# Fetching x and adding stored expert rows for six output tiles during the last three block pairs, on 8 cores

## The chip, the cores and the metric

The kernel runs on the eight cores of one Trainium2 chip. Each core runs the same program on its own 2,048 tokens; the cores exchange nothing. The metric is the time of one execution in device microseconds, taken on the slowest core. Engines are named as in the profile: PE (TensorE matmuls), PEld (its weight loads), DVE (VectorE), ACT (ScalarE), POOL (GpSimd) and SP (SyncE, which here only issues transfers). POOL issues the indirect transfers, SP the plain ones; both kinds run on the core's 16 DMA engines.

## The reference

```
xn = layernorm(x)                         # x: 2 x 8192 x 1024, float32
# part 1: a recurrence over time with a 128-wide state
u, sp = xn @ Wi.T + bi, xn @ Ws.T + bs
state = tanh(state @ A.T + u_t @ B.T) + sp_t ;  attn = (state @ C.T) @ Wo.T + bo
# part 2: 8 experts, each token goes to its best 2
logits = xn @ router_weight ; top 2, softmax over the two -> w
gate, up = (xn @ gate_up_proj[e])[0::2], (...)[1::2]      # clipped at 7
act = (up + 1) * gate * sigmoid(1.702 * gate)
down = act @ down_proj[e] + bias ;  ffn = sum of w * down over the two experts
y = x + attn + ffn
```

So every output row is x plus a dense part plus two expert rows. The two expert rows of a token are computed at different times, since the work is sorted by expert.

## The kernel before

A core's 2,048 tokens are 16 tiles of 128. The first stage normalises them, writes the normalised rows to DRAM (`xn_rows`) and sorts the 4,096 pairs of token and expert into 39 blocks of 128 rows (`NB`), by expert; a block holds one expert's rows, and the unfilled rest of an expert's last block is padding. `pos` and `posi` hold, for each token and each of its two choices, the row at which its result will stand.

The middle stage walks over the blocks two at a time, `j` = 0 to 19 (`NPS`; the last pair has one block, number 38). For a pair, POOL gathers the token rows (`xg`), PE transposes them and multiplies them with the gate and up halves of the expert's weights, DVE and ACT turn the sums into `act`, and in the next turn of the loop PE multiplies by the down halves; ACT scales the result into `out`, and SP stores it to `pair_rows` in DRAM. The weights lie in six double chunks (`wall`). POOL issues, in every turn, twelve indirect loads of chunks (`gap_load`), each of which moves data only when an expert's weights must be brought in; at all other times its indices are out of bounds and it moves nothing. PE still counts each of them, landed or empty, before it uses the chunk (`s_w`).

POOL works through its own list in order: in turn `j` it waits for the gate sums to have been read, loads chunk 0, gathers rows for pair `j + 2`, waits for the up sums (`s_ur`), loads chunk 1, then chunks 2 and 3, then 4 and 5.

The last stage, the tail, makes the 16 output tiles. Only when the last block has been stored does POOL begin: for each tile two indirect gathers of 128 rows from `pair_rows` into `rt`, one for each choice. SP loads x again (`xr`, eight buffers). PE sums the dense part and, through an identity matrix, the two gathered tiles in PSUM; DVE adds x into `yo`; SP stores `yo` to `y`. `rt`, `xr` and `yo` lie where the weights were. The order on each engine's queue is as written by hand; nothing reorders it.

Of the kernel before, what the change touches and what calls it, by code (L numbers as in the profile page):

```python
# [6 lines left out]
F32 = mybir.dt.float32  # L7
# [6 lines left out]
DM = 1024  # L14
# [24 lines left out]
NTP = (NTC + 1) // 2  # L39
NTA = 7  # L40
EARLY = 2

# [4 lines left out]
CF_BS, CF_MASK, CF_P1, CF_PM, CF_EPS = 0, 1, 2, 3, 4  # L47
CF_DESC, CF_E0, CF_TH, CF_KT, CF_TRI8, CF_I39, CF_EYE8, CF_N = 8, 16, 32, 128, 264, 328, 368, 376

# [45 lines left out]
def build_nc():  # L95
# [17 lines left out]
    with ExitStack() as es:  # L113
# [17 lines left out]
        def sem(name):  # L131
            return es.enter_context(nc.semaphore(name))
# [61 lines left out]
        sbi = in_xa("sbi", [128, 2, NB], I32)  # L194
        tb = in_xa("tb", [128, NB], I32)
        ltI = in_xa("ltI", [128, 2 * NCK * NPS], I32)
        sT = at("sT", [128, NTOK], BF16, o_xa)
# [12 lines left out]
        tmp = at("tmp", [128, 8, 512], BF16, o_tmp)  # L210
        Dt = sb("Dt", [128, LCH, NQ], BF16)
        SPb = sb("SPb", [128, 1 + TW], BF16)
        gw = sb("gw", [128, 2, NCH], BF16)
# [75 lines left out]
        def _(g):  # L289
# [59 lines left out]
            for j in range(NPS):  # L349
                if j + 1 < NPS:  # L350
                    g.wait_ge(s_gr, count_read(j, 0))
                    gap_load(0, j + 1)
                for b in blocks_in(j + 2):
                    if b >= NXG:
                        g.wait_ge(s_xTp, b - NXG + 1)
                    gather(b)
                if j + 1 < NPS:
                    g.wait_ge(s_ur, count_read(j, 0))
                    gap_load(1, j + 1)
                    g.wait_ge(s_gr, count_read(j, 1))  # L360
                    gap_load(2, j + 1)
                    g.wait_ge(s_ur, count_read(j, 1))
                    gap_load(3, j + 1)
                if 1 <= j:
                    for h in range(2):
                        g.wait_ge(s_mdn, count_read(j - 1, h))
                        gap_load(4 + h, j)
                if j == 2:
                    g.wait_ge(s_mtw, 1)
                    g.memset(wfm[:], 0.0).then_inc(s_wz, 1)  # L370
            for k in range(NOUT):
                g.wait_ge(s_st[k], 16 * len(range(k, NB, NOUT)))
            for t in range(NMC):
                if t >= 8:
                    g.wait_ge(s_mcb, t - 7)
                for ch in range(2):
                    rows_by(rt[:, t % 8, ch, :], d_rows, posi[:, ch * NMC + t:ch * NMC + t + 1],
                            s_rt[t % 8], top_row)

        @block.sync  # L380
        def _(s):
# [6 lines left out]
            for b in range(NB):  # L388
                s.wait_ge(s_o, nth(b, 1))
                s.dma_start(d_rows[b * 128:(b + 1) * 128, :], out[:, b % NOUT, :]).then_inc(s_st[b % NOUT], 16)  # L390
            s.wait_ge(s_ur, 2 * NB)

            def x_again(t):
                if t >= 8:
                    s.wait_ge(s_add, 2 * (t - 7))
                s.dma_start(xr[:, t % 8, :], d_xm[t * 128:(t + 1) * 128, :]).then_inc(s_xr[t % 8], 16)

            for t in range(8):
                x_again(t)
            for t in range(NMC):  # L400
                s.wait_ge(s_add, 2 * (t + 1))
                s.dma_start(d_y[t * 128:(t + 1) * 128, :], yo[:, t % 8, :]).then_inc(s_y[t % 8], 16)
                if t + 8 < NMC:
                    x_again(t + 8)
# [283 lines left out]
        def _(v):  # L688
# [196 lines left out]
            for j in range(NPS):  # L885
# [19 lines left out]
                if j == 1:  # L905
# [12 lines left out]
            for mc in range(NMC):  # L918
                pr = 2 * (mc % 3)
                v.wait_ge(s_mcb, mc + 1)  # L920
                v.wait_ge(s_xr[mc % 8], 16 * (mc // 8 + 1))
                if mc >= 8:
                    v.wait_ge(s_y[mc % 8], 16)
                for h in range(2):
                    hs = slice(h * 512, (h + 1) * 512)
                    c.inc(v.tensor_tensor(yo[:, mc % 8, hs], pb[pr + h][:], xr[:, mc % 8, hs], ALU.add), s_add)  # L926

# [136 lines left out]
def prep_inputs(L0_attn_x, L0_attn_Wi, L0_attn_bi, L0_attn_Ws, L0_attn_bs,  # L1064
# [53 lines left out]
    cf[:, CF_TH:CF_TH + 96] = np.repeat(th.reshape(-1), 8)[None, :]  # L1118
    cf[0:8, CF_EYE8:CF_N] = np.eye(8)
    cf[:, CF_KT:CF_KT + 136] = np.tile(128.0 * np.arange(17), 8)[None, :]  # L1120
    e = np.arange(8)
    cf[:, CF_TRI8:CF_TRI8 + 64] = (e[None, :] < e[:, None]).reshape(1, 64)
# [41 lines left out]
```

## Time and profile before

| | us |
|---|---|
| three runs | 724.80, 740.35, 723.01; median 724.8 |
| the profiled execution | 724.82 |
| its span on the slowest core (core 1) | 723.2 |
| spans of the eight cores | 683.2 to 723.2 |

Over the whole span PE is busy for 78%, DVE 46%, POOL 45% and ACT 30%. Shares of the whole span say little here, because the tail has other limits than the middle stage: its PE, DVE and POOL are mostly idle while the DMA engines are not. Times inside the trace count from the start of the span of the core shown, which is core 1 where no other is named.

### The profile page before, as it was taken

The numbers are of one execution on the slowest core, as the hardware profiler recorded it, in microseconds if no ns is written. First come the engines' busy times: TensorE is split into PE (matmuls) and PEld (weight loads), VectorE is DVE, ScalarE is ACT, GpSimd is POOL, SyncE is SP. The second block draws the span as 40 slices with busy tenths as digits, with TensorE's granted clock in tenths as the row PEclk, the third lists the DMA queues.
The fourth block names the chain that finished last, engine by engine and source line by source line (L and its number), as shares of the span: only waits on it lengthen the run. The fifth ranks groups of instructions, "written<-read, shape, count | busy, mean of one in ns | idle before, by whom it ended". The sixth has DMA issues, their size and how long they took to land.

```text
span 723.2 us, 12537 instructions; the slowest of 8 cores (683.2 to 723.2 us)
## 1 busy us (share of the span) xinstructions
PE 562.8 (78%) x3225; PEld 277.9 (38%) x3225; DVE 331.0 (46%) x731; ACT 217.1 (30%) x381; POOL 323.8 (45%) x328
## 2 busy tenths in 40 slices
PE   0558656797898888999899988967899899853771
PEld 0554322343444444444344444423344444321220
DVE  4934636264454354455253455451554465401342
ACT  2875401133322332334334332321223232320000
POOL 0000456353644554555454564552455554337520
PEclk9999768799999999999999999997999999995897
DMA  8998997927997959459489892997491441139998
GB/s 245 283 229 190 137 170 116 154 47 155 176 173 140 173 123 199 97 86 189 92 159 164 169 164 60 191 159 135 90 228 31 86 105 31 31 89 285 334 379 351
DMA packets 60333, 116.02 MB, mean 160 GB/s; under 512 B 32176, under 2 KB 35504, under 8 KB 54896
## 3 DMA queue, kind: packets, MB, share of 16 engines
q0 software_dynamic: 45152, 74.92, 57.5%
q1 hardware_dynamic: 14976, 40.11, 16.3%
q8 instruction: 36, 0.59, 0.3%
q10 hardware_dynamic: 144, 0.19, 0.1%
q14 instruction: 25, 0.20, 0.1%
HBM read 598.31 MB, written 22.81 MB: 859 GB/s over the span
## 4 chain that ended last, share of the span: by engine, by line
PE 34%; DMA 26%; issue 14%; DVE 9%; another core or an unknown queue 7%; POOL 4%; ACT 3%; SPq 2%; DVEq 1%; ACTq 0%; POOLq 0%
PE pb L591 16%; DMA wall<-W,ltI 14%; PE pb L610 13%; DMA xt<-xm 4%; DMA xn_rows<-xn 3%; POOL wall L310 3%; DMA xr<-xm 3%; PE ptr L559 2%; DVE tmp L866 2%; DMA wall<-W 2%; SPq L383 2%; PE ptr L550 1%; DVE yo L926 1%; ACT tmp L1013 1%
## 5 line engine op out<-in xcount | busy, mean ns | idle before, releaser
L310 POOL DMA_INDIRECT wall<-W,ltI x228 | 230.2, 1010 | 253.0 <-DVE tmp L872 86.7
L591 PE MATMUL pb<-wall,xT 128*128 x1248 | 299.1, 390 | 28.9 <-DMA wall<-W,ltI 19.3
L591 PEld LDWEIGHTS pb<-wall,xT 128*128 128x128 bf16 x1248 | 120.4, 100 | 165.4 <-issue 49.9
L610 PE MATMUL pb<-wall,aT 128*128 x624 | 141.9, 382 | 10.2 <-ACT out L1025 5.2
L866 DVE TENSOR_TENSOR tmp<-pb,wall 128x512 bf16<-128x512 f32 x78 | 53.5, 687 | 147.2 <-PE pb L591 123.6
L610 PEld LDWEIGHTS pb<-wall,aT 128*128 128x128 bf16 x624 | 59.7, 98 | 77.7 <-issue 14.3
L1025 ACT ACTIVATE out<-pb,tkw 128x512 bf16<-128x512 f32 x78 | 54.0, 693 | 58.1 <-PE pb L610 57.0
L1009 ACT ACTIVATE gw<-prec 128x64 bf16<-128x64 f32 x96 | 21.4, 223 | 153.5 <-PE prec L496 106.0
L1019 ACT COPY aT<-ptr 128x1024 bf16<-128x1024 bf16 x39 | 39.5, 1012 | 91.5 <-PE ptr L559 71.0
L875 DVE TENSOR_TENSOR tmp<-tmp 128x512 bf16<-128x512 bf16 x78 | 32.8, 420 | 69.7 <-ACT tmp L1013 58.9
L872 DVE TENSOR_TENSOR tmp<-pb,wall 128x512 bf16<-128x512 f32 x78 | 53.3, 684 | 20.7 <-PE pb L591 17.5
L1013 ACT ACTIVATE tmp<-tmp 128x512 bf16<-128x512 bf16 x78 | 46.1, 631 | 44.9 <-DVE tmp L867 40.7
L878 DVE SCALAR_TENSOR_TENSOR act<-tmp 128x512 bf16<-128x512 bf16 x78 | 54.0, 692 | 10.9 <-DVE tmp L875 5.9
L310 POOL DMA_INDIRECT xg<-xn_rows,tokI x39 | 39.7, 1017 | 19.3 <-issue 10.2
L926 DVE TENSOR_TENSOR yo<-pb,xr 128x512 f32<-128x512 f32 x32 | 20.1, 683 | 60.4 <-issue 33.3
L310 POOL DMA_INDIRECT rt<-pair_rows,posi x32 | 32.0, 999 | 22.2 <-DMA pair_rows<-out 8.4
L550 PE MATMUL ptr<-ca_s,xg 128*128 128x128 bf16 x312 | 24.6, 223 | 21.1 <-DVE xT L861 17.9
L426 PE MATMUL pb<-ca_s,xn 128*128 128x128 bf16 x104 | 13.1, 306 | 24.5 <-ACT xn L943 24.3
L682 PE MATMUL pb<-rt,ca_s 128*128 128x512 bf16 x32 | 14.6, 456 | 21.8 <-DMA rt<-pair_rows,posi 18.0
L550 PEld LDWEIGHTS ptr<-ca_s,xg 128*128 128x128 bf16 x312 | 19.2, 99 | 30.5 <-issue 27.8
L861 DVE COPY xT<-ptr 128x1024 bf16<-128x1024 bf16 x39 | 26.6, 683 | 8.6 <-PE ptr L550 8.4
L496 PE MATMUL prec<-gw,ca_s 128*128 128x64 bf16 x96 | 18.6, 194 | 14.1 <-ACT gw L1009 13.9
(167 smaller groups left out, 411.3 us busy)
## 6 DMA issues: line engine op xcount, KB each, us to landing
pair_rows<-out SPq DMA_DIRECT2D x39, 256.0 KB
xt<-xm SPq DMA_DIRECT2D x16, 512.0 KB, 15.1
xr<-xm SPq DMA_DIRECT2D x16, 512.0 KB
y<-yo SPq DMA_DIRECT2D x16, 512.0 KB, 16.5
wall<-W POOLq DMA_DIRECT2D x4, 1152.0 KB, 24.4
xn_rows<-xn SPq DMA_DIRECT2D x16, 256.0 KB, 23.0
wall<-W,ltI POOLq DMA_INDIRECT x228
wall<-W POOLq DMA_DIRECT2D x2, 1024.0 KB, 13.8
```

The lines of the kernel that those rows point to most:

```text
L310: g.indirect_dma_start(out=dst, out_offset=None, in_=src, in_offset=bass.IndirectOffsetOnAxis(ap=idx, axis=0), bounds_check=top, oob_is_er ...
L550: ins = t.transpose(t6[:, dc * 128:(dc + 1) * 128], xg[:, b % NXG, dc * 128:(dc + 1) * 128], eye)
L591: ins = t.matmul(bank[:], xT[:, b % 4, dc, :], weights(b, o_w[k], dc), start=(dc == 0), stop=(dc == NDC - 1))
L610: ins = t.matmul(pb[4 + b % 2][:], aT[:, b % 2, fc, :], weights(b, o_w[4 + h], fc), start=(fc == 0), stop=(fc == NDC - 1))
L866: c.after(c.inc(v.tensor_tensor(gg, pb[b % 2][:], bias(b, 2 * h), ALU.add), s_gr))
L872: c.after(c.inc(v.tensor_tensor(uu, pb[2 + b % 2][:], bias(b, 2 * h + 1), ALU.add), s_ur))
L875: then(v.tensor_tensor(tt, gg, sg, ALU.mult))
L878: ins = v.scalar_tensor_tensor(act[:, b % 4, h * 512:(h + 1) * 512], uu, 1.0, tt, ALU.add, ALU.mult)
L926: c.inc(v.tensor_tensor(yo[:, mc % 8, hs], pb[pr + h][:], xr[:, mc % 8, hs], ALU.add), s_add)
L1013: c.inc(a.activation(tmp[:, 4 * (b % 2) + 2, :], tmp[:, 4 * (b % 2), :], ACT.Sigmoid, scale=ALPHA), s_sg)
L1019: c.inc(a.copy(aT[:, b % 2], t6.rearrange("p (a b) -> p a b", a=NDC)), s_aTv)
L1025: c.inc(a.activation(out[:, b % NOUT, h * 512:(h + 1) * 512], pb[4 + b % 2][:], ACT.Copy, scale=tkw[:, b:b + 1]), s_o)
```

## The change

Six tiles (`NPRE`) are treated ahead.

- SP, which stores one block after another, also issues one load of x right after each of the stores of blocks 28 to 33, into six new tiles `xp`, in a region that is free by then. In the tail it loads x only for tiles 6 to 15.
- In the turns j = 17, 18 and 19 (`JPRE` = 17) POOL issues four more gathers each, for two tiles, into two buffers `re`. The source is cut at row 256(j - 1): rows of blocks below 2(j - 1) are fetched, others are out of bounds and leave the buffer as it is. Before them POOL waits for those blocks to be stored and for DVE to have zeroed the buffer. They stand ahead of the loads of chunks 2 and 3.
- DVE zeroes `re` in turn 15 and after each use, and at the end of turns 17, 18 and 19 adds the two gathered tiles to `xp`: four adds of 128 x 1024 in a turn. In turn 19, ahead of these, it zeroes the `rt` buffers of the six tiles (128 x 12288).
- In the tail POOL still issues 32 gathers, but with the indices `posL`: for tiles 0 to 5 each row that was already added gets an index out of bounds. POOL also waits for the zeroing of `rt`. PE does all that it did. DVE takes `xp` in place of `xr` for tiles 0 to 5.
- The small tables `tb` and `ltI` move to places of their own.

```diff
+NPRE = 6
+JPRE = 17
+        o_D, o_S = take(2 * LCH * NQ), take(2 * (1 + TW))
+        re = [at("re%d" % k, [128, 2, DM], BF16, (o_D, o_S)[k]) for k in range(2)]
+        xp = [at("xp%d" % k, [128, DM], F32, o_xa + 8192 + 4096 * k) for k in range(NPRE)]
...
+                if j >= JPRE:
+                    q = j - JPRE
+                    for k in range(NOUT):
+                        g.wait_ge(s_st[k], 16 * len(range(k, 2 * (j - 1), NOUT)))
+                    for t in (2 * q, 2 * q + 1):
+                        g.wait_ge(s_ez, t + 1)
+                        for ch in range(2):
+                            rows_by(re[t % 2][:, ch, :], d_rows[0:256 * (j - 1), :],
+                                    posi[:, ch * NMC + t:ch * NMC + t + 1], s_re[t % 2], top_early[q])
+                if j + 1 < NPS:
                     g.wait_ge(s_gr, count_read(j, 1))
                     gap_load(2, j + 1)
...
+            g.wait_ge(s_rz, 1)
+            g.wait_ge(s_posL, 1)
...
-                    rows_by(rt[:, t % 8, ch, :], d_rows, posi[:, ch * NMC + t:ch * NMC + t + 1],
+                    rows_by(rt[:, t % 8, ch, :], d_rows, posL[:, ch * NMC + t:ch * NMC + t + 1],
...
+                t = b - 28
+                if t == 0:
+                    s.wait_ge(s_state, 4)
+                    s.wait_ge(s_mwf, 2)
+                if 0 <= t < NPRE:
+                    s.dma_start(xp[t][:], d_xm[t * 128:(t + 1) * 128, :]).then_inc(s_xp[t], 16)
...
-            for t in range(8):
+            for t in range(NPRE, NPRE + 8):
                 x_again(t)
...
+                if j == 2:
+                    then(v.tensor_tensor(bF[:], pos[:], cf[:, CF_PT:CF_PT + NPAIR], ALU.is_ge))
+                    then(v.scalar_tensor_tensor(pF[:], bF[:], -8192.0, pos[:], ALU.mult, ALU.add))
+                    c.inc(v.tensor_scalar(posL[:], pF[:], 8192.0, None, ALU.add), s_posL)
+                if j == 15:
+                    for k in range(2):
+                        c.inc(v.memset(re[k][:], 0.0), s_ez)
+                if j == NPS - 1:
+                    c.inc(v.memset(rt[:, 0:NPRE], 0.0), s_rz)
+                if j >= JPRE:
+                    for t in (2 * (j - JPRE), 2 * (j - JPRE) + 1):
+                        v.wait_ge(s_xp[t], 16)
+                        v.wait_ge(s_re[t % 2], 32 * (t // 2 + 1))
+                        then(v.tensor_tensor(xp[t][:], re[t % 2][:, 0], xp[t][:], ALU.add))
+                        then(v.tensor_tensor(xp[t][:], re[t % 2][:, 1], xp[t][:], ALU.add))
+                        if t + 2 < NPRE:
+                            c.inc(v.memset(re[t % 2][:], 0.0), s_ez)
...
+                if mc < NPRE:
+                    x_in = xp[mc]
+                else:
+                    x_in = xr[:, (mc - NPRE) % 8]
+                    v.wait_ge(s_xr[(mc - NPRE) % 8], 16 * ((mc - NPRE) // 8 + 1))
```

POOL's list from turn 17 to the end, before the change (`wall` are the weight chunks, `xg` the token rows, `rt` the tail's gathers):

```order
86 L310 DMA wall<-W,ltI 128x4608 x2
87 L310 DMA xg<-xn_rows,tokI 128x1024
88 L310 DMA wall<-W,ltI 128x4608 x6
89 L310 DMA wall<-W,ltI 128x4096 x4
90 L310 DMA wall<-W,ltI 128x4608 x8
91 L310 DMA wall<-W,ltI 128x4096 x8
92 L310 DMA rt<-pair_rows,posi 128x1024 x32
```

And the same stretch of POOL's list in the changed kernel (`re_117` and `re_118` are the two new buffers):

```order
86 L320 DMA wall<-W,ltI 128x4608 x2
87 L320 DMA xg<-xn_rows,tokI 128x1024
88 L320 DMA wall<-W,ltI 128x4608 x2
89 L320 DMA re_117<-pair_rows,posi 128x1024 x2
90 L320 DMA re_118<-pair_rows,posi 128x1024 x2
91 L320 DMA wall<-W,ltI 128x4608 x4
92 L320 DMA wall<-W,ltI 128x4096 x4
93 L320 DMA wall<-W,ltI 128x4608 x4
94 L320 DMA re_117<-pair_rows,posi 128x1024 x2
95 L320 DMA re_118<-pair_rows,posi 128x1024 x2
96 L320 DMA wall<-W,ltI 128x4608 x4
97 L320 DMA wall<-W,ltI 128x4096 x4
98 L320 DMA re_117<-pair_rows,posi 128x1024 x2
99 L320 DMA re_118<-pair_rows,posi 128x1024 x2
100 L320 DMA wall<-W,ltI 128x4096 x4
101 L320 DMA rt<-pair_rows,posL 128x1024 x32
```

Three groups of four gathers now stand between chunk loads; nothing else on POOL has changed its place.

DVE's list in the changed kernel, at the end of the last turn and the start of the tail (before, the row of `act` was followed directly by the 32 adds into `yo`):

```order
857 L907 SCALAR_TENSOR_TENSOR act<-tmp 128x512
858 L948 MEMSET rt 128x12288
859 L953 TENSOR_TENSOR xp_123<-re_117,xp_123 128x1024
860 L954 TENSOR_TENSOR xp_123<-re_117,xp_123 128x1024
861 L953 TENSOR_TENSOR xp_124<-re_118,xp_124 128x1024
862 L954 TENSOR_TENSOR xp_124<-re_118,xp_124 128x1024
863 L976 TENSOR_TENSOR yo<-pb,xp_119 128x512 x2
```

The zeroing and four adds stand between the last `act` and the first output tile.

## Rows read from the trace of the kernel before

**Rows 1.** All cores: span, mean granted clock.
```profile
core 1: 723.2 us, clock 0.937
core 5: 686.5 us, clock 0.952
```
**Rows 2.** Stretches: length, busy us by engine, PEclk, DMA share, GB/s.
```profile
600.00:620.00 20.00, 19.64 (x110) 9.55 (x108) 12.03 (x25) 6.86 (x10) 9.15 (x10) 1.00 0.06 13
...
645.90:659.00 13.10, 0.00 (x0) 0.00 (x0) 0.00 (x0) 0.00 (x0) 7.99 (x8) 0.63 0.93 253
659.00:690.00 31.00, 22.42 (x72) 8.05 (x72) 8.83 (x14) 0.00 (x0) 20.96 (x21) 0.77 1.00 325
690.00:723.20 33.20, 13.92 (x52) 4.87 (x52) 11.31 (x18) 0.00 (x0) 3.00 (x3) 0.81 0.93 363
```
**Rows 3.** DMA queues and issues, 646 to 723 us.
```profile
q1 hardware_dynamic: 4752, 17.04, 62.5%
q0 software_dynamic: 2560, 8.39, 33.4%
...
xr<-xm SPq DMA_DIRECT2D x16, 512.0 KB
```
**Rows 4.** Chain of waits near the end: start, us, what.
```profile
694.01 18.96 DMA xr<-xm
```
**Rows 5.** The tile rt: duration ns min/median/max, first and last start.
```profile
L310 POOL DMA_INDIRECT rt<-pair_rows,posi x32: 994/998/1006, 649.0 to 693.8; - x32
```
**Rows 6.** Timeline of the tail: start, us, instruction, idle before it and its releaser.
```profile
649.00 1.00 POOL L310 DMA_INDIRECT rt<-pair_rows,posi  x1 [8.35 <-DMA pair_rows<-out]
661.06 0.59 PE L682 MATMUL pb<-rt,ca_s 128*128 128x512 bf16 x1 [15.56 <-DMA rt<-pair_rows,posi]
663.10 1.29 DVE L926 TENSOR_TENSOR yo<-pb,xr 128x512 f32<-128x512 f32 x2 [29.24 <-issue]
```
**Rows 7.** Landing times: the tile y on core 1; gathers in core 5's tail.
```profile
DMA to landing us min/median/max: 8.4/16.5/22.9
...
rt<-pair_rows,posi POOLq DMA_INDIRECT x32, 9.2
```
**Rows 8.** DVE's timeline, end of turns 17 and 18, and after the last act.
```profile
593.32 0.68 DVE L861 COPY xT<-ptr 128x1024 bf16<-128x1024 bf16 x1
601.62 0.69 DVE L866 TENSOR_TENSOR tmp<-pb,wall 128x512 bf16<-128x512 f32 x1 [7.62 <-PE pb L591]
616.62 0.69 DVE L878 SCALAR_TENSOR_TENSOR act<-tmp 128x512 bf16<-128x512 bf16 x1
621.34 0.69 DVE L866 TENSOR_TENSOR tmp<-pb,wall 128x512 bf16<-128x512 f32 x1 [4.03 <-issue]
625.65 0.69 DVE L872 TENSOR_TENSOR tmp<-pb,wall 128x512 bf16<-128x512 f32 x1 [2.99 <-remote]
633.17 0.69 DVE L878 SCALAR_TENSOR_TENSOR act<-tmp 128x512 bf16<-128x512 bf16 x1
```
**Rows 9.** POOL's timeline, turns 17 and 18, and the last chunk loads.
```profile
586.96 0.99 POOL L310 DMA_INDIRECT wall<-W,ltI  x1 [0.27 <-issue]
590.16 1.18 POOL L310 DMA_INDIRECT wall<-W,ltI  x1 [0.27 <-issue]
610.87 0.99 POOL L310 DMA_INDIRECT wall<-W,ltI  x1 [0.27 <-issue]
622.84 0.99 POOL L310 DMA_INDIRECT wall<-W,ltI  x1 [0.27 <-issue]
634.96 0.99 POOL L310 DMA_INDIRECT wall<-W,ltI  x1 [11.13 <-PE pb L610]
```
**Rows 10.** Groups by line and shape: busy us, mean ns of one.
```profile
L908 DVE MEMSET w<- 128x256 bf16 x1 | 0.3, 272 | 0.2 <-DVE Mf L907 0.2
L794 DVE TENSOR_TENSOR geb<-cf_s,s 128x312 f32<-128x312 f32 x1 | 0.5, 476 | 0.0
```
**Rows 11.** Chain of waits, turn 13.
```profile
472.11 25.91 DMA wall<-W,ltI
```

More of the change, by code:

```diff
@@ L47 @@
 CF_BS, CF_MASK, CF_P1, CF_PM, CF_EPS = 0, 1, 2, 3, 4
-CF_DESC, CF_E0, CF_TH, CF_KT, CF_TRI8, CF_I39, CF_EYE8, CF_N = 8, 16, 32, 128, 264, 328, 368, 376
+CF_DESC, CF_E0, CF_TH, CF_KT, CF_TRI8, CF_I39, CF_EYE8, CF_PT, CF_N = 8, 16, 32, 128, 264, 328, 368, 376, 408
 class Count:
@@ L194, in build_nc @@
         sbi = in_xa("sbi", [128, 2, NB], I32)
-        tb = in_xa("tb", [128, NB], I32)
-        ltI = in_xa("ltI", [128, 2 * NCK * NPS], I32)
         sT = at("sT", [128, NTOK], BF16, o_xa)
@@ L210, in build_nc @@
         tmp = at("tmp", [128, 8, 512], BF16, o_tmp)
-        Dt = sb("Dt", [128, LCH, NQ], BF16)
-        SPb = sb("SPb", [128, 1 + TW], BF16)
+        o_D, o_S = take(2 * LCH * NQ), take(2 * (1 + TW))
+        Dt = at("Dt", [128, LCH, NQ], BF16, o_D)
+        SPb = at("SPb", [128, 1 + TW], BF16, o_S)
+        re = [at("re%d" % k, [128, 2, DM], BF16, (o_D, o_S)[k]) for k in range(2)]
+        xp = [at("xp%d" % k, [128, DM], F32, o_xa + 8192 + 4096 * k) for k in range(NPRE)]
+        tb = sb("tb", [128, NB], I32)
+        ltI = sb("ltI", [128, 2 * NCK * NPS], I32)
+        posL = sb("posL", [128, NPAIR], I32)
         gw = sb("gw", [128, 2, NCH], BF16)
@@ L269, in build_nc @@
         s_y = [sem("s_y%d" % k) for k in range(8)]
+        s_xp = [sem("s_xp%d" % k) for k in range(NPRE)]
+        s_re = [sem("s_re%d" % k) for k in range(2)]
+        s_posL, s_ez, s_rz = sem("s_posL"), sem("s_ez"), sem("s_rz")
         s_mB, s_mBb, s_mW, s_B, s_W = sem("s_mB"), sem("s_mBb"), sem("s_mW"), sem("s_B"), sem("s_W")
@@ L299, in _ @@
             top_row = g.to_reg(NB * 128 - 1)
+            top_early = [g.to_reg(256 * (JPRE + q - 1) - 1) for q in range(NPRE // 2)]
             def spec_load(k):
@@ L390, in _ @@
                 s.dma_start(d_rows[b * 128:(b + 1) * 128, :], out[:, b % NOUT, :]).then_inc(s_st[b % NOUT], 16)
+                t = b - 28
[4 more added lines that the diff above has]
+                    s.dma_start(xp[t][:], d_xm[t * 128:(t + 1) * 128, :]).then_inc(s_xp[t], 16)
             s.wait_ge(s_ur, 2 * NB)
             def x_again(t):
-                if t >= 8:
+                k = (t - NPRE) % 8
+                if t - NPRE >= 8:
                     s.wait_ge(s_add, 2 * (t - 7))
-                s.dma_start(xr[:, t % 8, :], d_xm[t * 128:(t + 1) * 128, :]).then_inc(s_xr[t % 8], 16)
-            for t in range(8):
+                s.dma_start(xr[:, k, :], d_xm[t * 128:(t + 1) * 128, :]).then_inc(s_xr[k], 16)
+            for t in range(NPRE, NPRE + 8):
                 x_again(t)
@@ L402, in _ @@
                 s.dma_start(d_y[t * 128:(t + 1) * 128, :], yo[:, t % 8, :]).then_inc(s_y[t % 8], 16)
-                if t + 8 < NMC:
+                if t >= NPRE and t + 8 < NMC:
                     x_again(t + 8)
@@ L920, in _ @@
                 v.wait_ge(s_mcb, mc + 1)
-                v.wait_ge(s_xr[mc % 8], 16 * (mc // 8 + 1))
+                if mc < NPRE:
[3 more added lines that the diff above has]
+                    v.wait_ge(s_xr[(mc - NPRE) % 8], 16 * ((mc - NPRE) // 8 + 1))
                 if mc >= 8:
@@ L925, in _ @@
                     hs = slice(h * 512, (h + 1) * 512)
-                    c.inc(v.tensor_tensor(yo[:, mc % 8, hs], pb[pr + h][:], xr[:, mc % 8, hs], ALU.add), s_add)
+                    c.inc(v.tensor_tensor(yo[:, mc % 8, hs], pb[pr + h][:], x_in[:, hs], ALU.add), s_add)
         @block.scalar
@@ L1118, in prep_inputs @@
     cf[:, CF_TH:CF_TH + 96] = np.repeat(th.reshape(-1), 8)[None, :]
-    cf[0:8, CF_EYE8:CF_N] = np.eye(8)
+    cf[0:8, CF_EYE8:CF_EYE8 + 8] = np.eye(8)
     cf[:, CF_KT:CF_KT + 136] = np.tile(128.0 * np.arange(17), 8)[None, :]
+    pt = np.zeros((2, NMC))
+    pt[:, 0:NPRE] = 128 * (2 * (JPRE - 1) + np.arange(NPRE) // 2 * 2)
+    cf[:, CF_PT:CF_N] = pt.reshape(1, NPAIR)
     e = np.arange(8)
```

## The prediction

> **What bounds the kernel now.** I read the views in this order: the spans of the cores, the stretches of the tail, its DMA queues, the chain of waits at its end, and then the timelines of DVE and POOL in the last turns, since the change puts work there.
>
> The spans differ by 40 us from core to core [rows 1]; core 1 sets the time, so the sum is made on core 1: 723.2 us of span and 724.82 for the execution, 1.6 us around it. The median of the three runs is 724.8, the same.
>
> In the last full turns PE is the bound: busy 19.64 of 20 us, with a DMA share of 0.06 [rows 2]. In the tail it is turned round. From 645.9 us on, PE and DVE are mostly idle, the DMA share is 0.93, then 1.00, then 0.93 [rows 2], and the chain's last long piece is a wait of 18.96 us for a load of x that was issued at 694.0 [rows 4]. The tail is 723.2 - 645.9 = 77.3 us long and moves 17.04 + 8.39 MB [rows 3]. Less the store of block 38 (0.26 MB) this is 25.17 MB: 16 tiles of x at 0.524 MB, 32 gathers at 0.262, 16 stores of y at 0.524. That makes 326 GB/s. The first 13.1 us, nearly all x, ran at 253 GB/s, the last 33.2, rich in stores, at 363 [rows 2].
>
> **The tail after the change.** Six loads of x leave it: 6 x 0.524 = 3.15 MB. Twelve gathers shrink. Turn 17 takes the rows of blocks 0 to 31, turns 18 and 19 those below 34 and 36. The 4,096 pairs fill at least 32 blocks and at most 39, so between 78% (all seven spare blocks full and late) and 100% of these rows are early; I take 90%: 12 x 0.262 x 0.9 = 2.83 MB. So 5.98 MB go and 19.2 remain.
>
> At 326 GB/s 19.2 MB take 58.9 us, 18.4 less. What goes is reading, though. If the 8.4 MB of stores run at the 363 GB/s of the last stretch, they take 23.1 us and the 16.8 MB of reads the other 54.2, which is 310 GB/s; 5.98 MB of reads are then 19.3 us. So bytes alone would end the span at 704 to 705.
>
> A second limit doesn't move: POOL still issues 32 gathers, the first at 649.0, one each 1.27 us (1.00 and a gap of 0.27 [rows 5, 6]). The last starts at 649.0 + 31 x 1.27 = 688.4, against 693.8 now [rows 5]. After it come its landing, PE, DVE's 1.29 us and the store. The landing is 9.2 us by the median of core 5's tail [rows 7], and at least some 3; the step from PE's first matmul to DVE's add took 2.0 [rows 6]; the store took 8.4 at the least and 16.5 in the median [rows 7]. At the low ends this gives 688.4 + 3 + 2 + 1.3 + 8.4 = 703, with 9.2 it is 709. The stores can also begin earlier: now the first tile waits 15.56 us for its gathers beside eight loads of x [rows 6]. Later, six tiles need hardly any bytes, so they come every 2.54 us (two issues) from about 655. In 659 to 664 the DMA engines then have less to do than they can, some 2 to 3 us lost. Both ways meet at 706 to 707, and I take 706.5, 16.7 us less.
>
> **The middle stage.** Each item with its cover:
> - *POOL, turn 17.* Four gathers take 5.1 us after the load that ends at 588.0 [rows 9]: 588 to 593. Chunks 2 and 3 of the next turn move by up to 5 us; PE needs them over 10 us later. In turn 18 the gathers stand from 611.9 to 617, and the list then ends near 627 rather than 623.8. Behind it was an idle of 11.13 us up to 634.96 [rows 9]. The four gathers of turn 19 fit in 627 to 632. Cost 0. Were that idle gone, the loads counted by PE for the last block would be late one for one.
> - *DVE, adds.* From 0.476 us for 312 float32 elements and 0.69 for 512 (the same class of add, out of PSUM), one element costs 1.07 ns [rows 8, 10], so an add of 1,024 takes 0.69 + 0.55 = 1.24; twelve are 14.9 us. The memset of 256 elements took 0.272 [rows 10]: 0.45 ns an element if 0.16 of it is fixed, 1.06 if nothing is. One buffer `re` (2,048) costs 1.1 to 2.2 us.
> - *DVE, end of turn 17.* Free from 594.0 to 601.62 [rows 8], 7.6 us, against 4 x 1.24 + 2 x 1.1 = 7.2, and up to 9.4. Up to 2 us are passed on, and PE's banks hold them. Cost 0 to 1.
> - *DVE, end of turn 18.* Free from 617.3 to 621.34 [rows 8]: 4.0 us. The same 7.2 to 9.4, and the second tile's gathers land about 620. So the gate sum of block 38 comes at 625 to 627, 3 to 5 us late; but the up sum stood waiting until 625.65 anyway [rows 8]. Passed on: 0 to 3. I take 1.
> - *DVE, end of turn 19.* Zeroing `rt` (12,288 elements) takes 5.6 to 13.0 us from 633.9 [rows 8], so to 639.5 or 646.9; POOL asks for it at 649.0. The adds then end at 644 to 652, ahead of the first tile at 655. Cost 0, with 2.1 us to spare at the long end.
> - *SP.* The six loads of x leave with the stores of blocks 28 to 33, half a microsecond of issue each, beside a DMA share of about a half. Three tiny DVE operations in turn 2: under 1 us, beside waits. Cost 0.
>
> Two of DVE's new operations stand beside POOL's issues, and whether they share a path is a question the rows answer in part: POOL's issues beside a working DVE took 0.99 us, once 1.18 [rows 9]. So I charge POOL 0.2 us an issue at most, under 3 us for twelve gathers, which its idle time covers. The Trainium skill ("SBUF — State Buffer", section "SBUF: two separate sides") speaks against the change here: a VectorE operation with two SBUF inputs holds off a GpSimd operation that reads SBUF for its whole length, as one in a two-port mode does. By it the adds would cost POOL an estimated 14.9 us over three turns, some 5 in each, still within its idle times in turns 18 and 19 and no change of the sum; its result on the path is the second rival.
>
> **Sum.** 723.2 - 16.7 + 1 = 707.5 of span; with 1.6 around it 709.1, and I say **709 us**, 2.2% less than 724.8.
>
> **The rivals.**
> - *The latencies stay (18%).* If gathers and stores land late for reasons other than bytes in front of them, as the first gather did with 649.0 to 661.06 [rows 6], the end is 688.4 + 12 + 3.3 + 16.5 = 720.2; with core 5's 9.2 it is 717. Time 717 to 722. For it: POOL's last issue moves by only 5.4 us. Against: DMA share 1.00 in the middle of the tail [rows 2], so the waits are queues of bytes.
> - *The long zeroing holds POOL (10%).* If DVE's memset keeps POOL from writing descriptors for its whole length, the loads at 634.96 and after, which PE's last down product counts, wait until up to 646.9. They follow at 1.27 us each, the last product starts some 8 to 10 us late, and the tail with it: about 719. The row against it: POOL's issues stay at 0.99 beside a busy DVE, and the longest here is 1.18 [rows 9].
> - *The slower side (4%): DVE stands in front of late gathers.* At the ends of turns 17 and 18 DVE waits for `re` before it reads the next gate sum; with 7.2 us of work in 7.6 us of room any lateness beyond about 2 us reaches PE. The gathers share POOL's queue with expert weights; a wait for these once took 25.91 us [rows 11]. It turns into a loss above 17 us of added waits, and into more than 2% slower above 31. Two waits of 20 give 709 + 40 = 749. Against: the queue has only empty loads in turn 18, DMA share 0.06 [rows 2].
> - *The rows are not early (3%).* If most rows of the six tiles still counted as late, or the shrunk gathers moved all bytes, only x is saved: 3.15 MB / 0.326 = 9.7 us, 716.
>
> **How the numbers follow.** The forecast has the remaining 65%, with a range of its own of 703 to 714: the floor of 703 + 1.6, less 1 to 2 for a faster start of the stores, and above it 709 + 1.6 + 3. The range to hold the time 8 times in 10 reaches over the second and third rivals' 719 and most of the first: **702 to 720**. Within 2% is what this kernel's measurement can't tell from no change: 710.3 to 739.3. Of the forecast's 65% about 50 lie below 710.3, and 4 come from cores that gain more: **faster 0.54, same 0.42, slower 0.04**.
>
> **What would show it.** In the changed kernel's tail: 19 to 19.5 MB moved; the first add into `yo` by 656 relative to a start of gathers at 649, and the next five at 2.5 us; the last gather 39.4 us after the first; the last store within 18 us of it. In turn 18: the gate read of block 38 3 to 5 us after where it stood, and the last down product at most 3 us later. The prediction falls if PE waits for DVE in turns 18 or 19 for more than 3 us, if POOL waits for the zeroing of `rt`, if an `re` gather takes over 8 us to land, or if another core than core 1 becomes the slowest with a tail of over 70 us.

## The result, and the profile after

| | before | after |
|---|---|---|
| median of four runs each, us | 724.8 | 743.0 |
| lowest run | 723.0 | 735.9 |
| ratio after / before, 95% interval | | 1.023 (1.013 to 1.033) |
| profiled execution | 724.8 | 744.7 |
| its span on the slowest core (core 1 in both) | 723.2 | 743.1 |
| median span of cores 0 to 3 / 4 to 7 | 714.6 / 692.9 | 737.1 / 700.2 |

The change makes the kernel slower; whether by more than 2% the interval leaves open. The forecast was 709 us with a range of 702 to 720. The ratio and the times compared below leave out executions in which one die (cores 0 to 3 or 4 to 7) was disturbed as a whole, here those of 740.35 and 807.27 us; e3, e6, e8, e14 and e15 had no others, so of them only the stretches within the profile are read.

One table places the loss. It cuts each core's end in two at the first tail gather: the **distance** from POOL's gather of block 38 (turn 17) to that gather, and the **tail** from there to the end of the span. The distance lies between two rows of POOL's timeline, so it can be read in every kernel.

| us, cores 0 to 7 | distance | tail |
|---|---|---|
| before | 67.4 66.0 67.3 66.8, 67.3 63.1 63.3 66.0 | 73.2 74.2 74.9 79.9, 77.2 72.8 72.7 75.4 |
| after | 87.4 101.6 89.1 100.5, 82.9 83.4 83.5 83.9 | 64.5 64.1 69.1 70.2, 58.5 58.3 58.2 59.0 |

On core 1, which the sum was made for, block 38's gather came 5.6 us earlier (583.0 to 577.4; on core 2 it came 8.6 later, so this is scatter), the distance grew by 35.6 and the tail shrank by 10.1: together +19.9, the difference of the spans. Against the 57.5 us forecast from the first tail gather on (706.5 less 649.0) the tail came out at 58.2 to 59.0 on cores 4 to 7, but at 64.1 on core 1, where it brought 10.1 of the 16.7 us promised. The middle stage, priced at +1 us, lost 16 to 20 us on cores 4 to 7 and 20 to 36 on cores 0 to 3.

DVE on core 1 in turn 19 after (start, duration, engine, line, operation, out and in, and in brackets the idle time before and what ended it):

```profile
648.50 0.69 DVE L907 SCALAR_TENSOR_TENSOR act<-tmp 128x512 bf16<-128x512 bf16 x1
651.70 10.30 DVE L948 MEMSET rt<- 128x12288 bf16 x1 [2.51 <-issue]
661.91 1.16 DVE L953 TENSOR_TENSOR xp<-re,xp 128x1024 f32<-128x1024 bf16 x1
663.18 1.23 DVE L954 TENSOR_TENSOR xp<-re,xp 128x1024 f32<-128x1024 bf16 x1
```

POOL and then PE on the same core in the same stretch:

```profile
649.58 14.35 POOL L320 DMA_INDIRECT wall<-W,ltI  x1 [8.73 <-PE pb L639]
664.20 1.07 POOL L320 DMA_INDIRECT wall<-W,ltI  x1 [0.27 <-issue]
...
652.10 0.61 PE L588 MATMUL ptr<-ca_s,act 128*128 128x128 bf16 x8
666.98 1.44 PE L639 MATMUL pb<-wall,aT 128*128 x3 [14.27 <-DMA wall<-W,ltI]
```

The zeroing row reads 10.30 us with 2.51 of idle ahead of it for which no wait is named. DVE's work before it ended at 649.2 and the next began at 661.9, so it took 12.7 us, 1.04 ns an element. Beside it one empty chunk load of POOL, 0.99 us in all but one of [rows 9], reads 14.35. PE counts that load before its last down product and stands still for 14.27 us; the first tail gather follows the product and its store.

DVE's first adds in the tail of core 5 after, and the sixth pair of them; the last line is the sixth pair before, on the same core:

```profile
646.58 1.29 DVE L976 TENSOR_TENSOR yo<-pb,xp 128x512 f32<-128x512 f32 x2 [19.11 <-PE pb L712]
649.99 1.29 DVE L976 TENSOR_TENSOR yo<-pb,xp 128x512 f32<-128x512 f32 x2 [2.12 <-PE pb L712]
652.07 1.29 DVE L976 TENSOR_TENSOR yo<-pb,xp 128x512 f32<-128x512 f32 x2 [0.79 <-PE pb L712]
653.80 1.29 DVE L976 TENSOR_TENSOR yo<-pb,xp 128x512 f32<-128x512 f32 x2 [0.44 <-PE pb L712]
...
657.25 1.29 DVE L976 TENSOR_TENSOR yo<-pb,xp 128x512 f32<-128x512 f32 x2 [0.44 <-PE pb L712]
...
636.88 1.29 DVE L926 TENSOR_TENSOR yo<-pb,xr 128x512 f32<-128x512 f32 x2 [1.94 <-PE pb L683]
```

Each such row is one output tile. The first starts 9.3 us after the core's first gather (637.3) and the next three 3.4, 2.1 and 1.7 us apart. Before, on the same core, it was much the same: 10.1 us after the first gather (613.7), and then 3.4, 2.1 and 1.7. The gain comes later: the sixth tile stands at 20.0 us against 23.2, the last at 52.5 against 58.5. Core 1 moved these bytes in its tail (queue, packets, MB, share of 16 engines):

```profile
q1 hardware_dynamic: 3888, 13.90, 53.8%
q0 software_dynamic: 2560, 5.40, 28.3%
```

That is 19.3 MB from 676 us on, against the 25.4 of [rows 3]; both hold the store of block 38, 0.26 MB. The gathers fell by 2.99 MB, so about 95% of the twelve gathers' rows were early, where the working took 90%.

### The profile page after: what moved, and what is told of

Read it like the earlier page. It is cut to its first block, busy times and chain, and to the rows that moved or that the text cites. A ratio compares the mean times of both kernels' runs of the same rounds, so it can differ in the third digit from the quotient of the medians.

```text
span 743.1 us, 12607 instructions; the slowest of 8 cores (691.2 to 743.1 us)
## 1 busy us (share of the span) xinstructions
PE 574.4 (77%) x3225; PEld 282.3 (38%) x3225; DVE 367.3 (49%) x753; ACT 216.7 (29%) x381; POOL 355.1 (48%) x340
## 4 chain that ended last, share of the span: by engine, by line
PE 44%; DMA 19%; issue 12%; DVE 9%; another core or an unknown queue 6%; ACT 3%; POOL 3%; SPq 2%; DVEq 1%; ACTq 0%; POOLq 0%
PE pb L620 19%; PE pb L639 16%; DMA wall<-W,ltI 9%; DMA xt<-xm 4%; DMA xn_rows<-xn 3%; PE ptr L588 2%; DVE tmp L895 2%; POOL wall L320 2%; DMA wall<-W 2%; SPq L405 2%; PE ptr L579 2%; DVE tmp L901 1%; PE prec L525 1%; DVE tmp L904 1%
## 5 line engine op out<-in xcount | busy, mean ns | idle before, releaser
L320 POOL DMA_INDIRECT wall<-W,ltI x228 | 248.7, 1091 | 245.6 <-DVE tmp L901 86.0
L639 PE MATMUL pb<-wall,aT 128*128 x624 | 155.1, 406 | 33.8 <-DMA wall<-W,ltI 18.7
L639 PEld LDWEIGHTS pb<-wall,aT 128*128 128x128 bf16 x624 | 62.6, 103 | 111.2 <-issue 55.4
L320 POOL DMA_INDIRECT rt<-pair_rows,posL x32 | 31.9, 997 | 23.9 <-DMA pair_rows<-out 11.0
L455 PE MATMUL pb<-ca_s,xn 128*128 128x128 bf16 x104 | 13.1, 306 | 24.8 <-ACT xn L993 24.6
L579 PEld LDWEIGHTS ptr<-ca_s,xg 128*128 128x128 bf16 x312 | 19.9, 101 | 30.9 <-issue 28.4
L896 DVE TENSOR_SCALAR tmp<-tmp 128x512 bf16<-128x512 bf16 x78 | 24.6, 315 | 8.3
L902 DVE TENSOR_SCALAR tmp<-tmp 128x512 bf16<-128x512 bf16 x78 | 23.2, 298 | 8.3
L976 DVE TENSOR_TENSOR yo<-pb,xp 128x512 f32<-128x512 f32 x12 | 7.5, 684 | 39.8 <-issue 30.2
```

The source lines that it names most:

```text
L320: g.indirect_dma_start(out=dst, out_offset=None, in_=src, in_offset=bass.IndirectOffsetOnAxis(ap=idx, axis=0), bounds_check=top, oob_is_er ...
L579: ins = t.transpose(t6[:, dc * 128:(dc + 1) * 128], xg[:, b % NXG, dc * 128:(dc + 1) * 128], eye)
L639: ins = t.matmul(pb[4 + b % 2][:], aT[:, b % 2, fc, :], weights(b, o_w[4 + h], fc), start=(fc == 0), stop=(fc == NDC - 1))
```

## The experiments

Sixteen kernels ran, on four chips. What is compared is the distance by core, since it repeats better than the time of the slowest core: on cores 0 to 3 it differed by at most 1.6 us between the two profiles of x alone (e5, e10) and by at most 2 us among the three of kernels with gathers and no adds (e7, e13, e16). Where a kernel shows more and longer waits on one die (0 to 3 in before's and after's own profiles and in the first four experiments, 4 to 7 in all later ones), I call the other the quiet die.

### The zeroing: taken away, halved, cut in pieces

```diff
-                    c.inc(v.memset(rt[:, 0:NPRE], 0.0), s_rz)
+                    c.inc(v.memset(rt[:, 0, 0, 0:2], 0.0), s_rz)       # e1
+                    c.inc(v.memset(rtz[:], 0.0), s_rz)                 # e2: the same bytes as 6,144 float32
+                    for t in range(NPRE): for ch in range(2):          # e3: twelve of 1,024
+                            c.inc(v.memset(rt[:, t, ch], 0.0), s_rz)
```

> The changed kernel, but DVE zeroes only two elements of rt in place of 12,288; stale values are left in the rows that the tail no longer fetches. Theory A (the long zeroing on DVE holds POOL's issue of the weight loads before the last down product, and so the tail): that POOL issue falls from 14.35 us to about 1, the PE wait of 14.27 us before the last down product falls to 2, the first gather of the tail stands 80 to 88 us after the gather of block 38 on core 1 (now 101.6), and the time falls by 12 to 16 us, from 743 to 727 to 731. Theory B (the loss lies in the early gathers and adds of turns 17 and 18, on DVE and in the DMA queues): 740 to 746, with PE waiting elsewhere.

> The changed kernel, with the same bytes of rt zeroed at the same place as 6,144 float32 elements in place of 12,288 bf16. Theory A: a zeroing of half the length (6.4 us rather than 12.8) holds POOL for about half as long, the issue before the last down product takes 7 to 9 us and the time falls by 6 us to about 737. If the length goes by bytes, nothing changes. Theory B: nothing changes, 740 to 746.

> The changed kernel, with the zeroing of rt as twelve memsets of 1,024 bf16 elements in place of one of 12,288, same place, same bytes. If a DVE instruction holds POOL only until that instruction ends, POOL's issue takes at most 2 to 4 us and the time is that of the kernel without the zeroing, 727 to 732. If DVE, once it has the path, keeps it over all twelve, or if plain occupation of DVE is what counts, the issue still takes 12 to 14 us and the time is 740 to 746.

| | distance, cores 0 to 3, 4 to 7 | longest POOL issue on cores 4 to 7, turn 19 | profiled run |
|---|---|---|---|
| after | 87 102 89 101, 83 83 84 84 | 13.1 | 744.7 |
| e1 | 76 88 81 88, 69 69 72 70 | 1.8 | 734.4 |
| e2 | 83 89 82 95, 77 79 78 76 | 6.7 | 733.6 |
| e3 | 76 89 79 87, 69 68 73 69 | under 2 | - |

The zeroing costs 12 to 14 us on the quiet die, and 13.8 on core 1 (101.6 against 87.8). Half as many elements cost about half of it, pieces of the same total nothing: POOL is held by one instruction at a time, not by DVE's load. The rest, about 5 us there and 9 to 22 on the other die, is something else; on core 1 it is 21.8 us, more than the zeroing. For that reason e1's time missed what was expected (734.4, expected 727 to 731).

### Parts of the change alone

```diff
 # e4: no early gathers, no adds, no zeroing; x early, the tail gathers only later rows
 # e5: x early alone; the tail gathers all rows
-                    rows_by(rt[:, t % 8, ch, :], d_rows, posL[:, ch * NMC + t:ch * NMC + t + 1],
+                    rows_by(rt[:, t % 8, ch, :], d_rows, posi[:, ch * NMC + t:ch * NMC + t + 1],
 # e6: f32 zeroing, rt's behind the adds and behind the last chunk loads
+                    v.wait_ge(s_w[5], 32 * NPS)
+                    c.inc(v.memset(rtz[:], 0.0), s_rz)
 # e7: gathers, no adds, no zeroing     # e8: adds, no gathers, no zeroing of rt
```

> Only what the tail gains: x of six tiles is loaded early and the tail leaves out the early rows of six tiles, but there are no early gathers, no adds of them and no zeroing, so those rows are missing from the sum. If the tail is bound by its bytes (the prediction's first step), the tail is 58 to 62 us on each core, the middle stage is that of the kernel before, and the time is 707 to 712. If the latencies stay, 717 to 722. Theory B without the tail's gain would show 722 to 728.

> One part alone, complete and correct: x of six tiles is loaded during pairs 14 to 16 and used by the first six tiles of the tail; the tail gathers all rows as before; no early gathers, adds or zeroing. The runs so far put the tail at 58 to 69 us when 5.98 MB leave it. Theory bytes: 3.15 MB less at 326 GB/s is 9.7 us, tail 63 to 70 us, time 8 to 10 us below the kernel before. Rival (the tail gains by its gathers, as POOL's 32 issues and their landing set it): tail 70 to 77, time within 4 us of before.

> The changed kernel with the zeroing written as float32 (rt and re), and that of rt moved behind the four adds of turn 19 and behind a wait for the last weight chunk to have landed, so that it no longer stands beside the loads that the last down product counts. Theory A: PE's wait before the last down product is 2 us as before, the zeroing of 6.4 us ends before the last block is stored and the distance from the gather of block 38 to the first gather of the tail is 68 to 70 us on cores 4 to 7; on cores 1 and 3 it keeps the other 15 to 20 us that the run without zeroing showed. Time 727 to 736, not below the kernel before. If the zeroing is late, POOL waits for it and the distance grows by up to 6.

> The changed kernel without the zeroing of rt, with the twelve early gathers and DVE's waits for them, but with no adds and no zeroing of re (two elements stand in for each), so the early rows are missing from the sum. Measured by the distance from the gather of block 38 to the first gather of the tail: 63 to 64 us on cores 4 to 7 and 67 to 69 on cores 0 to 3 without any early work, 69 to 72 and 76 to 88 with all of it. Theory G (the gathers, by DMA and POOL's queue, cost this): 69 to 72 and 76 to 88 here too, with ACT's stall of 10.7 us in turn 17 on cores 1 and 3. Theory D (DVE's adds cost it): 63 to 65 and 67 to 70, no such stall.

> The other half: twelve adds and the zeroing of re on DVE in turns 17 to 19, but no early gathers, and no zeroing of rt, so the early rows are missing. Theory D: the distance from the gather of block 38 to the first gather of the tail is 69 to 72 us on cores 4 to 7 and 76 to 88 on cores 0 to 3. Theory G: 63 to 65 and 67 to 70.

| | distance, cores 0 to 3, 4 to 7 | tail | profiled run |
|---|---|---|---|
| e4 | 67 69 69 67, 63 64 63 64 | 66 64 67 67, 61 61 60 58 | 719.4 |
| e5 | 63 63 63 63, 65 66 66 66 | 64 66 67 65, 66 65 66 69 | 717.3 |
| e6 | 71 68 70 69, 80 86 86 100 | 59 59 62 62, 68 65 68 69 | - |
| e7 | 69 67 69 66, 75 83 77 84 | 60 60 60 58, 69 65 67 66 | 729.3 |
| e8 | 69 72 70 70, 71 68 69 73 | 59 58 61 62, 67 65 67 68 | - |

e4, the tail's gain alone, missed its expectation of 707 to 712 us: its tails are 58 to 61 us on the quiet die, as expected, but 64 to 67 on the slower one, and its time of 719.4 stands beside 724.3 to 731.7 for the kernel before on that chip. So even without any loss in the middle stage this one execution gained about 8 us, not 16. On the quiet die the gathers cost 3 to 6 us of the distance and the adds 6 to 9, both together 5 to 8 (e6). The early x costs nothing there (63 against 63 to 67 before), and by the means of the quiet dies it alone takes 9 us off the tail (74.5 before, 65.6 in e5). Fetching fewer rows takes off 6 more (59.9 in e4).

The adds cost by DVE's order, as turn 18 was feared to: PE's gate product of turn 19 waits for DVE to have read the sum before it, and DVE does that behind its adds. The wait is 4.0 to 5.1 us on cores 4 to 7. PE's waits on core 5 after (engine, tile and line, what for, us in total, times, longest):

```profile
PE pb L639 <- DMA wall<-W,ltI: 12.8, 1, 12.8
...
PE pb L620 <- DVE tmp L895: 5.1, 1, 5.1
```

### A stall that only kernels with early gathers have

In e7 the distance was 11 to 17 us above e5's on four cores. There ACT waits for PE's down product of turn 17 and the profile finds no releaser on the core ("remote"); PE then waits for ACT. In the changed kernel on core 1 it is the same:

```profile
ACT out L1075 <- remote: 15.2, 2, 10.6
PE pb L639 <- ACT out L1075: 9.6, 3, 7.4
```

The longest such wait of ACT's `out` is 0 on all cores of before, e5 and e8, at most 3.0 in e4, and 10.7 to 13.5 us on the worst core of after, e1, e2, e3, e6 and e7. Two experiments moved and emptied the gathers, and e7 was run again.

```diff
 # e9: e7 with the four gathers behind the loads of chunks 4 and 5, at the end of the turn,
 #     and without DVE's waits for them (POOL waits for them ahead of the tail)
 # e15: e7 with
-            top_early = [g.to_reg(256 * (JPRE + q - 1) - 1) for q in range(NPRE // 2)]
+            top_early = [g.to_reg(0) for q in range(NPRE // 2)]
 # e16: e7, word for word
```

> As the gathers-only kernel (no adds, no zeroing; the early rows are missing from the sum), but the four early gathers of turns 17, 18 and 19 stand at the end of POOL's turn, behind the loads of chunks 4 and 5, instead of ahead of chunks 2 and 3. Theory P (place): the 10 to 11 us in which ACT's write of out waits for PE's signal in turn 17 came because the four gathers stood between POOL's chunk loads and delayed chunks 2 to 5; then the largest such wait falls to 5 us or less on every core and the distance from POOL's gather of block 38 to the first tail gather reads 63 to 72 us on all eight. Theory R (the gathers themselves, or what they load): the waits of 10 to 11 us stay on three or four cores of one die, whose distances read 76 to 88 us, the others 66 to 72.

> The gathers-only kernel (no adds, no zeroing; the early rows are missing from the sum) with the bound of the twelve early gathers set to row 0, so that POOL issues them as before and they move next to nothing. Theory D (the rows that they move delay other engines' signals or instruction streams on the disturbed die): the waits of ACT and DVE marked remote stay under 5 us on all cores in turns 17 to 19, and the distance from block 38's gather to the first tail gather reads 63 to 72 us on all eight. Theory I (the issues themselves, POOL's work or the descriptors, do it): the disturbed die still shows waits of 8 to 12 us and distances of 76 to 85.

> The gathers-only kernel once more, word for word, on the same chip as the one with empty gathers. If the loss on one die belongs to the kernel, four cores of the one die read 75 to 85 us for the distance and the others 66 to 70; if it was chance, all eight read 66 to 70.

| | distance, cores 0 to 3, 4 to 7 | longest wait ACT `out` from "remote", cores 4 to 7 |
|---|---|---|
| e9 | 67 65 66 67, 80 81 77 86 | 0 0 0 0 |
| e15 | 66 67 65 68, 79 84 77 84 | 11.1 5.5 5.7 11.4 |
| e16 | 70 68 69 68, 85 84 79 86 | 11.0 9.9 6.3 11.8 |

Both first theories fell. Moved, the gathers no longer stall ACT's `out`, as theory P said, but DVE and `aT` instead, and the distance stays long; from DVE's timeline of e9, core 7:

```profile
609.85 0.69 DVE L904 TENSOR_TENSOR tmp<-pb,wall 128x512 bf16<-128x512 f32 x1 [8.07 <-remote]
...
636.21 0.69 DVE L904 TENSOR_TENSOR tmp<-pb,wall 128x512 bf16<-128x512 f32 x1 [10.61 <-remote]
```

In e9 DVE has no wait for the gathers at all, so these are not waits for rows. Emptied (e15 moves next to nothing), they cost about as much as full ones (e16, same chip), against theory D and as theory I had it; e16 repeated e7's pattern. ACT, then PE, then the software queue's bytes from 575 to 600 us on core 7 of e15:

```profile
589.20 1.26 ACT L1073 ACTIVATE out<-pb,tkw 128x512 bf16<-128x512 f32 x2 [11.36 <-remote]
...
578.37 3.61 PE L639 MATMUL pb<-wall,aT 128*128 x16
...
590.12 5.82 PE L639 MATMUL pb<-wall,aT 128*128 x16 [8.13 <-ACT out L1073]
...
q0 software_dynamic: 1473, 0.01, 2.7%
```

ACT waits here for PE's product and for the store that frees its buffer. By its row the product was done by 582.0; in the trace's record of semaphores PE's signal is written at 589.06, and none of the store's comes in that stretch. POOL's next chunk load, which waits for the same signal of PE and for nothing else, starts at 589.90. So it is PE's signal that is late. The twelve issues, or what stands around them in the program, bring the stall, not the rows. Why an issue of POOL makes a signal of PE late, and why on one die, no run shows.

### What holds POOL: the zeroing, or what stands behind it

The tail-only kernel got the zeroing back by itself.

```diff
+                if j == NPS - 1:
+                    c.inc(v.memset(rt[:, 0:NPRE], 0.0), s_rz)
```

> The tail-only kernel (x early, the tail gathers only later blocks, no early gathers or adds; the early rows are missing from the sum) with the zeroing of the six rt buffers in turn 19 put back alone, and POOL's wait for it. Theory L (DVE's one long zeroing holds POOL's issue of a chunk load, whatever else the turns do): the distance from block 38's gather to the first tail gather grows from 63 to 64 us (cores 4 to 7 of the tail-only kernel) and 67 to 69 (cores 0 to 3) by 8 to 14 us, to 72 to 82; one issue of POOL near the end reads 10 to 14 us; PE waits 7 to 14 us for it before its last down product. Theory C (the loss needs the gathers and adds beside it): 63 to 70 us on all cores, no POOL issue over 4 us.

The distances were 64 63 63 64, 67 70 67 67, and no issue was held, though two stood in the midst of the zeroing. DVE and then POOL on core 5:

```profile
633.09 10.30 DVE L936 MEMSET rt<- 128x12288 bf16 x1 [2.51 <-issue]
...
632.39 0.99 POOL L320 DMA_INDIRECT wall<-W,ltI  x1 [13.93 <-PE pb L630]
633.65 0.99 POOL L320 DMA_INDIRECT wall<-W,ltI  x1 [0.27 <-issue]
```

That overturned the reading so far (theory L). What e11 lacks is the add behind the zeroing, and the gathers. The rows had one more hint: most issues that fell into a zeroing of `re` between two adds read 2.94 to 3.13 us, in e8 too, which has no gathers. DVE and then POOL on core 5 of e8:

```profile
618.57 1.76 DVE L946 MEMSET re<- 128x2048 bf16 x1 [0.56 <-DVE xp L944]
620.25 1.16 DVE L943 TENSOR_TENSOR xp<-re,xp 128x1024 f32<-128x1024 bf16 x1
...
619.14 3.13 POOL L320 DMA_INDIRECT wall<-W,ltI  x1 [0.27 <-issue]
```

The same kernel holds the control, 4.7 us later on the same core. The zeroing of `re` is the same, nothing stands between it and the next operation either, but that one is the gate's add, which reads one input from PSUM:

```profile
623.30 1.76 DVE L946 MEMSET re<- 128x2048 bf16 x1 [0.56 <-DVE xp L944]
624.98 0.63 DVE L886 TENSOR_TENSOR tmp<-pb,wall 128x512 bf16<-128x512 f32 x1
...
623.87 0.99 POOL L320 DMA_INDIRECT wall<-W,ltI  x1 [0.27 <-issue]
```

The traces of all kernels with adds (after, e1, e2, e3, e6, e8, e12, e14) have 69 issues in a zeroing with the gate's add directly behind it, and all took 0.99 us. They have 139 in a zeroing, of `re` or of `rt`, with an add of two SBUF inputs directly behind it: 124 were held, each until 0.85 to 0.87 us after the end of that add. Of the other 15, six began in the first 0.15 us of the zeroing, and for eight the add's own gathers landed at most 0.6 us before the issue, or after it; one stays unexplained.

So three kernels took the add, the gathers, and the add's place in the queue.

```diff
 # e12: e8 (adds) with the full zeroing     # e13: e7 (gathers) with the full zeroing
 # e14: the changed kernel with
-                    c.inc(v.memset(rt[:, 0:NPRE], 0.0), s_rz)
+                    then(v.memset(rt[:, 0:NPRE], 0.0))
+                    c.inc(v.memset(rt[:, 0, 0, 0:2], 0.0), s_rz)
```

(`then` makes DVE wait until the operation is complete.)

> The adds-only kernel (no early gathers; the early rows are missing from the sum) with the full zeroing of turn 19 (128 x 12288 bf16) put back, right ahead of the first add as in the change. Theory W: the zeroing holds POOL only because an add that reads two operands from SBUF stands right behind it on DVE and claims the shared path while the zeroing still runs; gathers play no part. Then one issue of a chunk load reads 9 to 14 us on every core whose issue falls into the zeroing, and the distance from block 38's gather to the first tail gather is 76 to 84 us on the undisturbed die (67.7 to 72.6 us in the adds-only kernel). Theory G: the early gathers are needed for the hold; then no issue reads over 4 us and the distance stays at 68 to 73.

> The gathers-only kernel (no adds; the early rows are missing from the sum) with the full zeroing of turn 19 put back; behind it DVE has no add. Theory W (the add behind the zeroing is needed): no issue of POOL reads over 2 us in turn 19, and the distance on the undisturbed die stays at 66 to 70 us. Theory G (zeroing and gathers together hold POOL): one issue of 9 to 14 us, distance 76 to 84.

> The changed kernel, whole, with one thing added: behind the zeroing of turn 19 DVE waits for its completion and zeroes two elements once more before the first add. The add is then not at the head of DVE's queue while the long zeroing runs. Theory W: no issue of POOL reads over 4 us in turn 19, the distance on the undisturbed die falls from 83 to 84 us to 69 to 75, and the time from 743 us to about 725 to 735. Theory Z (the length of the zeroing is what holds POOL, whatever stands behind it): the issue stays at 10 to 14 us and the distance at 82 to 85.

| | distance, cores 0 to 3, 4 to 7 | longest issue of POOL in turn 19 |
|---|---|---|
| e12: zeroing, then adds | 83 83 83 82, 82 83 83 81 | 12.92 to 12.93, all eight cores |
| e13: zeroing, no adds | 68 67 70 67, 78 84 77 85 | under 2 |
| e14: zeroing, wait, adds | 74 72 74 71, 78 90 79 84 | under 2 |

Theory W (the add behind the zeroing does it) holds in all three. e12's POOL and DVE, core 1:

```profile
614.30 12.93 POOL L320 DMA_INDIRECT wall<-W,ltI  x1 [10.29 <-PE pb L630]
...
614.99 10.30 DVE L939 MEMSET rt<- 128x12288 bf16 x1 [2.51 <-issue]
625.21 1.16 DVE L943 TENSOR_TENSOR xp<-re,xp 128x1024 f32<-128x1024 bf16 x1
```

and e14's DVE and POOL, core 1, with the same work in the same order:

```profile
611.59 10.30 DVE L948 MEMSET rt<- 128x12288 bf16 x1 [2.51 <-issue]
622.02 0.06 DVE L949 MEMSET rt<- 128x2 bf16 x1
622.16 1.23 DVE L954 TENSOR_TENSOR xp<-re,xp 128x1024 f32<-128x1024 bf16 x1
...
610.77 0.99 POOL L320 DMA_INDIRECT wall<-W,ltI  x1 [1.62 <-PE pb L639]
612.04 0.99 POOL L320 DMA_INDIRECT wall<-W,ltI  x1 [0.27 <-issue]
```

In e12 the issue ends at 627.23, 0.86 us after the first add's end (626.37); in the changed kernel it is 0.86 too (663.93 and 663.07), and in e8 (622.27 and 621.41). An issue by itself takes 0.99, so I read it as work that starts when the first add is nearly done. e14 has two things between the zeroing and the add, the wait and a short operation; no run has one alone. The gain in time that was expected of it (to 725 to 735 us) isn't shown: the stall of the gathers stayed, and three executions took 732.75, 743.16 and 837.16 us beside 732.19 for the kernel before.

### The part that pays

> The x-only kernel once more, word for word, for a verdict: x of six tiles is fetched behind the stores of blocks 28 to 33, and nothing else is changed (the result is the whole one). If the early x is a gain by itself, its median is 10 to 15 us below that of the kernel before, a ratio of 0.980 to 0.986. If the two fast runs of the first measurement (713.4 and 717.3 beside 721.8 to 730.6) were luck, the ratio is 0.995 to 1.005.

x alone took 712.1, 713.9 and 718.5 us here and 713.4 and 717.3 in e5; the kernel before, on the same chip, 721.8 here and 721.8, 730.2 and 730.6 there. Medians 713.9 and 726.0, ratio 0.983, and the slowest of the five is below the fastest of the four. With one and three executions of before there is no interval worth giving. It computes the whole result, and is faster than the kernel before; the changed kernel did not run beside it.

## Why the prediction was wrong

- **End of turn 19, "cost 0".** This step failed: it cost 12 to 14 us on the quiet die, the largest loss there, and 13.8 on core 1. The working asked when `rt` would be zeroed and compared that with POOL's wait for it. The length was right (5.6 to 13.0 forecast, 12.7 measured). What it left out is who is kept waiting while it runs.
- **"POOL 0.2 us an issue at most".** Failed: on core 1 one issue of 14.35 us, and two of 3.13 beside the zeroings of `re` in turns 17 and 18. The rows that carried it, issues of 0.99 beside a busy DVE [rows 9], stood beside adds that read PSUM and short operations, none as long as the new ones. The one of 1.18 (590.16) was a hint: DVE's two operations beside it, `tmp<-tmp` of 0.42 us and `act<-tmp` of 0.69, read both inputs from SBUF.
- **The second rival had the effect and the place, 10% of chance, and a wrong cause.** It priced the hold at 8 to 10 us; it was 12 to 14. It named the memset; e11 and e13 show that a memset by itself holds nothing. The rule the prediction quoted from the Trainium skill ("SBUF — State Buffer", section "SBUF: two separate sides"), two SBUF inputs against a GpSimd instruction that reads SBUF, names the right operation, the add. By the page the one that starts first has the path for its own length; the trace shows more: the hold begins before the add starts, while the operation ahead of it runs. So "some 5 in each turn" came out at about 3.4 us in turn 18 (seven issues of e8, core 5, over their 0.99) and at 12 more than usual for one issue in turn 19.
- **End of turn 18, 1 us (0 to 3).** Right in mechanism, low in size: PE waited 4.0 to 5.1 us for the gate read, and the adds cost 6 to 9 us of the distance.
- **POOL's and DVE's cover in turns 17 and 18.** On the quiet die gathers cost 3 to 6 us where 0 stood. On the other die 9 to 22 were lost beyond the zeroing, and on core 1, which sets the time, these 21.8 us are the larger part of the 35.6. A late signal of PE is up to 10.6 of them (ACT's wait); no step and no rival had it. How the rest of the 21.8 divides stays open. The slower rival (4%, DVE in front of late gathers) is not what happened: DVE waited at most 0.8 us for `re` on core 5.
- **The tail, −16.7 us.** Held on the quiet die: 58.2 to 59.0 us against the 57.5 forecast. On core 1, for which it was made, it was −10.1, and in e4, without the middle stage's losses, the time fell by about 8 us. The bytes were right (19.0 MB without the store of block 38; 19.2 forecast) and so was POOL's pace on core 5, 39.3 us for the 31 issues. On core 1 these took 43.9 us, and DVE waited 7 to 8 us twice for signals ("remote" or "issue").
- **"The rows are not early" (3%), 716 us.** They were early, but the price of x alone, 9.7 us, is what x alone brought (12 us in time, 9 in the tail).
- **Chances.** Slower by 2% had 0.04. The gain came from a stage with idle engines, and the cost went to the stage where PE is busy 19.64 of 20 us [rows 2]. Each small delay there was called hidden by itself, and no rival took several of them together.

## What to carry to other kernels

When an edit puts a DVE operation with two SBUF operands on a queue, look at what stands directly ahead of it: POOL's next issue may be held through both. Put a wait and a short operation between a long operation and such an add (e14), or cut the long one in pieces (e3). Split a change that moves work into a saturated stage into what needs no engine there (here six transfers of x, −12 us) and what does (gathers, zeroing, adds), and try the first alone.

## What the hardware did that I had not expected

- A DVE add with both inputs in SBUF that waits for nothing but its turn holds POOL's issue while the operation ahead of it runs: 12.93 us beside a 12.7 us zeroing, 3.13 beside one of 2.2 us. With an add in its place that reads PSUM (69 issues), or with a wait and a two-element zeroing in between, the issue took 0.99.
- The zeroing's rows understate it: 10.30 us for 12.7 on the engine, the other 2.5 shown as idle time ahead with no releaser; the next operation's start tells. In e2, the same bytes as 6,144 float32 elements read 5.18 us, so the time goes by elements. The Trainium skill says so too ("VectorE: DVE Perf Modes", section "Zero memsets can be issued as uint32 (trn2)"): one cycle an element whatever the type. The halving from 10.30 to 5.18 us agrees.
- Twelve indirect gathers that move next to nothing cost four cores of one die 11 to 18 us against x alone and the other four 1 to 4 (e15 and e5). The signals that come late are PE's. The cause is open.
